# Cross-attention with a gate on one core: the last turned tile, two dots and one weight chunk change places

## The edit

Three places change. In value round 9 (`k == KT - 1`) ScalarE makes the high part of the last turned tile right after it has issued two loads, ahead of the high parts of value tile 9 and of gate tile 8, which wait for earlier stores; before, it stood behind both. In value round 1 VectorE computes both dots behind the two sums; before, one stood ahead of `add_bv` and one ahead of the gate's sum. At the start VectorE, and no longer ScalarE, makes the high part of the first chunk of `wkT`; the counts of the semaphores follow.

```diff
@@ sync
-            sync.wait_ge(qk_hi, 2 * C)
+            sync.wait_ge(qk_hi, 2 * C - 1)
@@ tensor
-                        pe.wait_ge(qk_hi, 2 * c + 2)
+                        pe.wait_ge(qk_hi, 2 * c + 1)
+                        if c == 0:
+                            pe.wait_ge(wk0_hi, 1)
@@ scalar
                 hi(wqT[:, HI, c], wqT_raw[:, c], qk_hi)
-                hi(wkT[:, HI, c], wkT_raw[:, c], qk_hi)
+                if c:
+                    hi(wkT[:, HI, c], wkT_raw[:, c], qk_hi)
...
             for k in range(KT + 1):
-                if k >= 2:
+                if 2 <= k < KT:
                     vT_hi_of(k - 1)
                 if k == KT - 1:
                     act.wait_ge(xT_lo, C)
                     for c in range(2):
                         act.dma_start(x_raw[:, c], io["xT"][1, :, c]).then_inc(xT_in[c], 16)
+
+                    vT_hi_of(k)
                 if 1 <= k < KT:
                     v_hi_of(k)
@@ vector
             dve.memset(zeros[:, :], 0.0).then_inc(zeros_made, 1)
-            for c in range(C):
-                lo(wqT[:, LO, c], wqT_raw[:, c], wqT[:, HI, c], qk_hi, 2 * c + 1, qk_lo)
-                lo(wkT[:, LO, c], wkT_raw[:, c], wkT[:, HI, c], qk_hi, 2 * c + 2, qk_lo)
+            dve.wait_ge(qk_in[0], 32)
+            dve.tensor_copy(wkT[:, HI, 0], wkT_raw[:, 0]).then_inc(wk0_hi, 1)
+            for c in range(C):
+                lo(wqT[:, LO, c], wqT_raw[:, c], wqT[:, HI, c], qk_hi, 2 * c if c else 1, qk_lo)
+                if c:
+                    lo(wkT[:, LO, c], wkT_raw[:, c], wkT[:, HI, c], qk_hi, 2 * c + 1, qk_lo)
+                else:
+                    lo(wkT[:, LO, c], wkT_raw[:, c], wkT[:, HI, c], wk0_hi, 1, qk_lo)
...
-                for b in dots_of[k][:1]:
+                for b in dots_of[k][:1] * (k != 1):
                     ctx_dot(b)
                 if 1 <= k < KT:
                     add_bv(k)
-                for b in dots_of[k][1:2]:
+                for b in dots_of[k][1:2] * (k != 1):
                     ctx_dot(b)
...
-                for b in dots_of[k][2:]:
+                for b in dots_of[k][2 * (k != 1):]:
                     ctx_dot(b)
```

More of the change, by code:

```diff
@@ L174, in build @@
         ident_zeroed, ident_made, half_made = sem("ident_zeroed"), sem("ident_made"), sem("half_made")
+        wk0_hi = sem("wk0_hi")
         qk_hi, qk_lo, wg1_hi, wg1_lo = sem("qk_hi"), sem("qk_lo"), sem("wg1_hi"), sem("wg1_lo")
```

## The program it belongs to

```
# x: (16, 512, 512), ctx: (16, 77, 512), weights 512 x 512, Wg: 1024 x 512, all float32
qp = x @ Wq + bq;  kp = ctx @ Wk + bk;  vp = ctx @ Wv + bv
w = softmax(einsum('bqd,bkd->bqk', qp, kp) / sqrt(512))
a = einsum('bqk,bkd->bqd', w, vp)
gate = concatenate((qp, a), -1) @ Wg + bg
out = a * mask[..., None] * sigmoid(gate) + x
```

## Baseline

| | |
|---|---|
| time, median of 3 | 404.05 us |
| profiled execution, time | 403.37 us |
| profiled execution, span | 401.6 us |
| TensorE matmul busy | 392.1 us (98%) |
| VectorE busy | 268.6 us (67%) |
| ScalarE busy | 230.2 us (57%) |
| GpSimd busy | 134.0 us (33%) |
| matmul busy from 0 to 5.8 us | 3.65 us |
| matmul busy from 64 to 72 us | 7.34 us |
| matmul busy from 108 to 119 us | 10.23 us |
| matmul busy from 119 to 380 us | 261.00 us |

### Profiler output for the unedited kernel

One profiled execution on the slowest core, in us unless ns is written; L12 is line 12 of the kernel. 1 busy time (PEld: TensorE's weight loads), 2 busy tenths in 40 slices (PEclk: granted clock), 3 DMA queues, 4 the chain that ended last, 5 costly groups with the idle time before them and its releaser, 6 DMA issues.

```text
span 401.6 us, 7363 instructions
## 1 busy us (share of the span) xinstructions
PE 392.1 (98%) x2386; PEld 359.9 (90%) x2386; DVE 268.6 (67%) x647; ACT 230.2 (57%) x587; POOL 134.0 (33%) x115
## 2 busy tenths in 40 slices
PE   7999999999999999999999999999999999999994
PEld 4889986888879999999999999999999999999992
DVE  4687548665337777777677677677677677677676
ACT  5654233323427667666666666666666666766653
POOL 0004116543939432423333332333333243242100
PEclk9999999999999999999999999999999999999997
DMA  7994633558989997888978888797888879688122
GB/s 255 397 416 178 153 87 127 197 173 279 276 298 286 341 273 199 265 213 277 235 219 268 219 258 224 250 248 208 261 220 280 188 270 265 186 267 257 72 79 78
DMA packets 43440, 92.78 MB, mean 231 GB/s; under 512 B 5099, under 2 KB 5099, under 8 KB 42763
## 3 DMA queue, kind: packets, MB, share of 16 engines
q1 hardware_dynamic: 42539, 90.75, 73.9%
q10 hardware_dynamic: 864, 1.57, 1.1%
HBM read 65.03 MB, written 27.27 MB: 230 GB/s over the span
## 4 chain that ended last, share of the span: by engine, by line
PE 93%; ACT 2%; DVE 2%; DMA 1%; POOL 1%; issue 1%; DVEq 0%; ACTq 0%
PE psum L427 52%; PE psum L349 22%; PE psum L455 4%; PE psum L461 4%; PE psum L454 4%; PE psum L460 4%; PE psum L372 3%; PE psum L440 2%; DMA wkT_raw<-in_wkT 1%; POOL wg L822 1%; PE psum L407 1%; ACT tanh_sb L602 0%; ACT vT L496 0%; DVE gx L768 0%; DVE vg_f L727 0%
## 5 line engine op out<-in xcount | busy, mean ns | idle before, releaser
L427 PE MATMUL psum<-ws,xT 128*128 128x296 f32 x1536 | 227.5, 303 | 0.0
L427 PEld LDWEIGHTS psum<-ws,xT 128*128 128x128 f32 x1536 | 218.7, 189 | 5.5
L822 POOL TENSOR_TENSOR xT<-x_raw,xT 128x512 fp32r<-128x512 f32 x64 | 82.5, 1291 | 147.9 <-ACT xT L610 147.9
L768 DVE SCALAR_TENSOR_TENSOR gx<-psum,rinv,gx 128x512 f32<-128x512 f32 x64 | 48.1, 751 | 50.4 <-PE psum L455 50.4
L602 ACT ACTIVATE tanh_sb<-gx 128x512 f32<-128x512 f32 x64 | 40.5, 633 | 54.0 <-DVE gx L768 53.9
L776 DVE SCALAR_TENSOR_TENSOR prod_sb<-tanh_sb,psum 128x512 f32<-128x512 f32 x64 | 44.0, 688 | 24.1 <-ACT tanh_sb L602 24.1
L570 ACT ACTIVATE gx<-psum 128x512 f32<-128x512 f32 x64 | 38.4, 599 | 37.6 <-DVE sc L744 37.6
L790 DVE SCALAR_TENSOR_TENSOR out_sb<-prod_sb,out_factor,x_rows 128x512 f32<-128x512 f32 x64 | 48.9, 765 | 0.4 <-issue 0.3
L610 ACT ACTIVATE xT<-x_raw 128x512 fp32r<-128x512 f32 x60 | 37.1, 620 | 0.1
L349 PE MATMUL psum<-wg,vT 128*128 128x512 f32 x120 | 29.8, 394 | 1.2 <-DVE vT L638 1.1
L349 PE MATMUL psum<-wv,ctxT 128*128 128x512 f32 x120 | 30.0, 398 | 0.0
(11 more groups left out here) (77 smaller groups left out, 422.2 us busy)
## 6 DMA issues: line engine op xcount, KB each, us to landing
x_rows<-in_x SPq DMA_DIRECT2D x32, 512.0 KB, 6.3
out_y<-out_sb SPq DMA_DIRECT2D x64, 256.0 KB, 2.3
x_raw<-in_xT SPq DMA_DIRECT2D x62, 256.0 KB, 5.2
v_dram<-v_st SPq DMA_DIRECT2D x20, 512.0 KB, 3.6
v_ext<-v_dram SPq DMA_DIRECT2D x32, 320.0 KB, 5.8
v_ext<-v_dram SPq DMA_DIRECT2D x16, 192.0 KB, 6.7
ctxT_raw<-in_ctxT SPq DMA_DIRECT2D x4, 640.0 KB, 10.2
ctx_rows<-in_ctx SPq DMA_DIRECT2D x4, 640.0 KB, 5.7
```

The costliest lines, as they stand in the source:

```text
L427: last = pe.matmul(ps[:, h, 0:HN], xT[b % 2][:, s, c, q], ws[b % 2][:, m, c, h, :], start=(c == 0 and (s, m) == PRODUCTS[0]), stop=(c == C ...
L768: dve.scalar_tensor_tensor(gx[:, n % 3, :], vgate_ps[n % 2][:, :], rinv[:, n % T:n % T + 1], gx[:, n % 3, :], ALU.mult, ALU.add).then_inc( ...
L822: pool.tensor_tensor(dst, src, f32(hi_), ALU.subtract).then_inc(made, 1)
```

## Timing with the edit

The edit saved 0.57% of the run time.

The changed kernel took 401.43 us (median of five, 401.2 to 402.07) against 404.05 us: 2.62 us less by the medians. The ratio of the two times is 0.9943 with a 95% interval of 0.9929 to 0.9957, that is 2.3 us less, with bounds of 1.7 and 2.9 us. The profiled execution has a span of 399.4 us against 401.6 us.

The account below looks back on a forecast made before the run. The prediction took TensorE to set the time, busy 392.1 of 401.6 us. Its terms of 0.5, 0.7 and 0.85 us sum to 2.05 us less, giving 402.0 us, range 401.3 to 402.9.

Parts of the forecast that it names:

- The start: First weight chunk: VectorE makes one high half beside ScalarE's, both there about 0.5 us sooner; minus 0.5 us.
- Value round 1: Both dots behind the sums: TensorE's two waits of 0.3 us, at transposes and second gate product, go; minus 0.7 us.
- a little more: In value round 1: what the modelled ends were expected to hide beyond the two listed waits, within the 0.7 us.
- The last turned tile: Last value round: tile waits ready for the transposes, TensorE's 0.8 us wait goes almost wholly; minus 0.85 us with weight load.
- The way to the other side: Main steps: loads behind later stores land some 4 us late, stalling ScalarE, then TensorE; about 405.0 us; slower 0.02.

## Afterwards

### Why the prediction was nearly right, and what it mis-sized

The prediction forecast 402.0 us (401.3 to 402.9), faster, by three waits of TensorE that end: 0.5 us at the start, 0.7 us in value round 1, 0.85 us in the last value round, 2.05 us together. Measured were 401.43 us, 2.62 us below the kernel before, and in a second set of runs 401.76 us, 1.97 us below it.

- **Main cause.** TensorE is busy 98% of the span and waited in three places ahead of the main steps for tiles that other engines made late: a high half at the start, a bias sum and the low half of a turned tile in value round 1, and the low half of the last turned tile. In each place, work that nobody awaited so soon stood ahead in the list of the engine. The change ends these waits, and what is gained goes on to the end but for what a late load gives back. By stretches of the traces, each from one start to a later one, they are worth 0.52, 1.00 and 0.90 us, 2.42 us together. With each part made alone, the kernel took 0.43, 1.25 and 0.79 us less, 2.47 us in sum, beside 2.62 and 1.97 us for all.
- **The start, forecast 0.5 us: right.** VectorE was to make one of the first two high halves while ScalarE makes the other. From the landing of the first weight chunk to the first product it took 0.68 us and not 1.20. Two readings were off without effect: VectorE's copy took 0.43 us (forecast 0.61 from another copy), as ScalarE's 0.63 us ended last; and before, ScalarE's second half began 0.53 us behind the first, not 0.61. With this part alone, the ratio was 0.9990 (0.9981 to 1.0000), so its gain is shown by the trace rather than by the time.
- **Value round 1, forecast 0.7 us: the mis-sized term.** It measured 1.00 us, 0.45 us at TensorE's transposes of the value tile and 0.55 us at the second gate product. The prediction took the listed waits of 0.3 and 0.3 us and "a little more". A listed wait begins at the modelled end of the last product, but in an unbroken row the next one starts before that end: these products last 0.39 us each and start 0.23 us apart (110.21 and 110.44 us in the trace before). So a listed wait is short by about the difference, 0.16 us, and here 0.29 and 0.36 us stood for 0.45 and 0.55 us.
- **Both dots had to go behind both sums: right.** With both dots between the bias sum and the gate's sum the transposes were as early, but the gate's sum was late, TensorE waited 1.31 us, and the whole kernel was no faster (ratio 1.0009). The prediction also said that the dots then fill the time in which ScalarE works on; that is right with hardly a margin: with the change, the turned tile was ready at 66.16 us, VectorE's difference began behind the second dot at 66.37 us and ended at 67.05 us, and TensorE's next weight load had waited 0.20 us for it.
- **The last turned tile, forecast 0.85 us: right.** It measured 0.90 us. The high part of the gate tile, 0.63 us on ScalarE, had held the turned tile up, as the prediction said: with the turned tile ahead of this part alone, and behind the value part, the stretch from TensorE's half of main step 0 to the last gate product was the same 1.75 us as with the tile ahead of both, 2.65 us before.
- **The way to the other side: right in kind, wrong in place and size.** The prediction said that loads behind the later stores could come late and stall ScalarE and then TensorE, to about 405.0 us, with 1 to 2 us to spare for the loads of batch 1. Those came in time. Late was the first load of batch 2, because SyncE waits for the last stores ahead of it: 2.4 us in each of the three profiles with the tile ahead of both parts. There the load was issued 1.94, 2.04 and 2.08 us behind TensorE's second transpose of probabilities; in the other five profiles, that of the kernel before and that with the tile between the parts among them, 0.21 to 0.30 us behind it.
- **What the late load cost.** In the three profiles with the tile ahead of both parts, ScalarE then waited 1.43, 2.33 and 2.45 us for the load, and TensorE lost nothing, 0.36 and 0.48 us. ScalarE's wait alone is no sign of the order: with the first weight chunk split and the old order, the load took 8.7 us to land, ScalarE waited 2.04 us, and TensorE lost 0.07 us. That the tile between the parts makes a faster kernel is not shown: alone, the two orders took 0.71 and 0.79 us less.
- **Luck in the sum.** The forecast of 2.05 us was 0.37 us short of what the three waits are worth, and the late load, of which the sum had nothing, gave back 0.36 to 0.48 us in two of three profiles. That the second set, at 1.97 us, came so near the forecast can owe something to these two errors of opposite sign.

### What to carry to other kernels

When one engine bounds the kernel, list its few waits and go back from each to the engine that made the awaited tile late; work that nobody awaits soon belongs behind the sums that others wait for, not between them. Size a wait by the distance between two starts, here and in an undisturbed round, and not by the idle time that the table lists: that was 0.13 to 0.19 us too small for the three waits of the value rounds, and at the start, where 1.0 us was listed, only 0.52 us was to be had. Before work with a store is put later, look for the load that waits for that store, and move the awaited tile past only that work which really holds it up.

### What the runs showed of the hardware

- **VectorE beside GpSimd.** A dot or a copy on VectorE whose inputs lie in SBUF was held up beside GpSimd's differences: the first dot took 1.78 us before, with GpSimd busy until 63.70 us, against 0.68 us alone; the copy took 1.11 us against 0.61. The bias sum, which reads one input from PSUM, took 0.68 us beside GpSimd. It is not always VectorE that waits: where a dot and a difference of GpSimd began together (65.76 and 65.75 us after), the dot took 0.69 us and the difference 1.84 us, against 1.29 us alone. The Trainium skill, page "SBUF — State Buffer", section "Who interferes with whom", says that VectorE and GpSimd share one pair of ports under an exclusive lock, and that a VectorE instruction with two SBUF inputs collides with a GpSimd one that reads SBUF, while one with at most one SBUF input outside the 2-port modes does not. The dot and the bias sum agree, with the numbers above. The copy has one SBUF input and was slowed all the same; whether it ran in a 2-port mode, no run here shows.
- **The rate of the first products differs from execution to execution.** The warm-up products, ten products of zeros ahead of the first real one, start 0.43 us apart at first (2.01, 2.44 and 2.87 us before). Before, the last of them lasted 0.38 us, a sign of the faster rate. With the split chunk alone all ten lasted 0.61 us or more, and the first real products went on at the slow rate until about 7 us, at a cost of 0.73 us (11.79 us less 11.06 us for the first stage). The granted-clock column shows 1.00 for all of the start, so the level is read from the starts alone. The Trainium skill, page "TensorE: Matmul & The Clock Gate", section "Wait — 56ns, not 53.3ns?", gives 426.7 ns from start to start for 512 columns at 1.2 GHz; the 0.43 us agree. The Trainium skill says on the same page, in "Part 1: The HAM clock gate", that the number of slow products at the start varies from run to run of one kernel. The profiles here agree: of the two profiles of the changed kernel, one has a last warm-up product of 0.38 us, and in the other all ten lasted 0.61 us or more.
- **Open.** Why the main step took 4.3333 us in one execution and 4.3265 to 4.3267 us in seven others, 0.4 us over the kernel, was not settled; the change is not the cause.
